# Turning token-shifted rows on TensorE, and copying and splitting them whole

**Profile.** How to read it: one execution, slowest core, us unless ns; L and a number is a source line. 1 busy time by engine, 2 the same in 40 slices (tenths; PEclk the granted TensorE clock), 3 DMA queues, 4 the chain that set the end, 5 groups by cost and what they waited for, 6 DMA issues and landing times. The chain is left out here.

```text
span 601.5 us, 12418 instructions; the slowest of 8 cores (595.5 to 601.5 us)
## 1 busy us (share of the span) xinstructions
PE 527.2 (88%) x4784; PEld 421.1 (70%) x4784; DVE 474.7 (79%) x875; ACT 352.9 (59%) x838; POOL 234.7 (39%) x162
## 2 busy tenths in 40 slices
PE   8759899999937978689999989877799999989895
PEld 7759799999824667456766666666666776666694
DVE  3999999999979787988888866544978888866334
ACT  3617576766542354367767765554557877667423
POOL 3404366342218443555455420224555554511111
PEclk9869899999967898689999989999979999999898
DMA  7493200000002000000000002000100000000001
GB/s 194 119 268 122 106 2 20 2 1 2 2 3 85 3 1 10 18 20 19 19 19 20 1 19 79 2 1 1 28 19 19 19 20 19 20 1 1 1 1 35
DMA packets 13388, 20.17 MB, mean 34 GB/s; under 512 B 3081, under 2 KB 8594, under 8 KB 13330
## 3 DMA queue, kind: packets, MB, share of 16 engines
q1 hardware_dynamic: 13330, 19.38, 11.5%
HBM read 13.81 MB, written 0.52 MB: 24 GB/s over the span
## 5 line engine op out<-in xcount | busy, mean ns | idle before, releaser
L1414 ACT ACTIVATE early<-bank,nmax 128x512 f32<-128x512 f32 (+3 forms) x128 | 66.1, 525 | 81.6 <-PE bank L1045 43.8
L608 PE MATMUL bank<-w,turned 128*128 128x128 f32 x576 | 73.6, 283 | 3.0 <-issue 3.0
L608 PEld LDWEIGHTS bank<-w,turned 128*128 128x128 f32 x576 | 70.7, 199 | 4.1 <-issue 3.1
L745 POOL TENSOR_TENSOR work<-work,sint 128x512 f32<-128x512 f32 x28 | 37.2, 1347 | 89.9 <-ACT work L730 87.7
L1558 DVE TENSOR_REDUCE nmax<-bank 128x2 f32<-128x1024 f32 (+1 forms) x64 | 51.2, 820 | 25.4 <-PE bank L1222 25.1
L461 ACT ACTIVATE turned<-bank,b 128x256 f32<-128x256 f32 x144 | 56.5, 478 | 22.0 <-PE bank L595 22.0
L113 POOL TENSOR_TENSOR nrm<-nrm,minus_half 128x16 f32<-128x16 f32 x16 | 58.8, 3674 | 4.8 <-DVE nrm L754 3.5
L554 POOL TENSOR_TENSOR acc<-acc,ys 128x256 f32<-128x256 f32 x32 | 26.9, 840 | 59.4 <-ACT ys L471 59.2
L1514 POOL TENSOR_TENSOR early<-v,rsum 128x512 f32<-128x512 f32 x16 | 27.2, 1699 | 54.6 <-DVE rsum L1565 54.6
L595 PE MATMUL bank<-xH,w1H 128*128 128x256 f32 x144 | 43.7, 303 | 1.3 <-POOL w1L L105 1.3
L1045 PE MATMUL bank<-early 128*64 128x512 f32 (+3 forms) x256 | 41.5, 445 | 0.2 <-DVE kL L106 0.2
(11 more groups left out here) (275 smaller groups left out, 1495.3 us busy)
## 6 DMA issues: line engine op xcount, KB each, us to landing
v2s<-v SPq DMA_DIRECT2D x30, 130.0 KB, 2.4
w_raw<-in_w SPq DMA_DIRECT2D x3, 768.0 KB, 8.5
w<-in_w SPq DMA_DIRECT2D x3, 768.0 KB, 10.5
early<-early SPq DMA_DIRECT2D x8, 128.0 KB, 2.8
wqkv_raw<-in_wqkv SPq DMA_DIRECT2D x1, 768.0 KB, 4.7
turned<-in_wqkv SPq DMA_DIRECT2D x1, 768.0 KB, 4.7
x<-in_x SPq DMA_DIRECT2D x2, 256.0 KB, 3.9
woT<-in_woT SPq DMA_DIRECT2D x1, 512.0 KB, 9.1
```

The source lines that it names most:

```text
L608: ins = e.matmul(m["bank"][:, 4 + i % 2, n * P:(n + 1) * P], m["hact"][:, i % 2, f, n * P:(n + 1) * P], m["w2"][:, x, f, :], start=(f == 0 ...
L745: return e.tensor_tensor(o[:, :, :, a:a + half], r[:, :, :, half - a:2 * half - a], m["sint"][:, l, :, t % NT, a:a + half].unsqueeze(2).br ...
L1414: ins = e.activation(m["p1"][:, h, KOFF[k]:KOFF[k] + KLEN[k]], m["bank"][:, FS + h, AT[k]:AT[k] + KLEN[k]], ACT.Exp, bias=m["nmax"][:, p % ...
```

**Old kernel.**

| what | value |
|---|---|
| time, median of 3 runs | 602.7 us (602.62 to 614.11) |
| profiled execution's own time | 603.22 us |
| span of the profiled core (core 4) | 601.5 us, 12418 instructions |
| cores' spans | 595.5 to 601.5 us |
| busy: PE, DVE, ACT, POOL | 527.2 (88%), 474.7 (79%), 352.9 (59%), 234.7 (39%) us |
| granted TensorE clock, 226.00 to 230.90 us | 0.50 |
| the same, 233.50 to 243.20 us | 1.00 |
| the same, 246.70 to 254.30 us | 0.50 |
| L985, norm of three tiles on DVE | 0.85 us |
| L988, their scaling, four tiles on DVE | 0.69 us |
| L745 + L760 of `cosines(0)` on DVE end | 241.87 us |
| ACT copies and squares of two banks (L730, L733), from 241.99 us | 2.06 us |

**Task.**

```python
x = x + s * g                                   # first half: chunk attention, gated by the experts
xn = _layernorm(x, axis=-1)
s = _L1_attn_ref(xn, W_qkv, b_qkv, W_o, b_o)    # rms norm, causal softmax attention
g = _silu(_L1_ffn_ref(xn, ...))                 # DEPTH = 2 layers
x = x + s * g

def shift_token(t):
    t1, t2 = jnp.split(t, 2, axis=-1)
    t2 = jnp.pad(t2, ((0, 0), (1, 0), (0, 0)))[:, :-1]
    return jnp.concatenate([t1, t2], axis=-1)

def _layer(x, ...):
    h = shift_token(x)
    q, k, v = jnp.split(h @ wqkv, 3, axis=-1)
    ...                                         # unit vectors, rotation, attention in windows of 64
    x = x + o @ wo
    h = shift_token(x)
    ...                                         # layer norm, gated feed forward
    return x
```

**Patch.** TensorE writes the turned rows with the shift already in them. It turns each tile whole into columns one later, then turns the lower 64 channels alone into the columns where they belong, over what the first lot left there; a matmul of one column with zeros fills column 0 of the upper half. That is 9 operations a sequence in place of 4. The copy and the split are one operation of 128 partitions each, and the memsets of column 0 go. The second and third group of the chunk attention's rows become one group of four tiles. In VectorE's order the norm of that group now stands behind `cosines` of tile 0, and one split of the group behind it.

```diff
-def shifted_high(e, m, s, bank, cols=slice(0, T)):
-    half, end = D // 2, min(cols.stop, T - 1)
-    e.activation(m["hH"][0:half, s, cols], m["bank"][0:half, bank, cols], ACT.Copy)
-    return e.activation(m["hH"][half:D, s, cols.start + 1:end + 1], m["bank"][half:D, bank, cols.start:end], ACT.Copy)
...
+def shifted_turns(e, m, s, bank):
+    half = D // 2
+    e.matmul(m["bank"][half:D, bank, 0:1], m["identb"][:, half:D], m["causal0"][:, 0:1], start=True, stop=True)
+    for n in range(NT):
+        k = P if n < NT - 1 else P - 1
+        e.transpose(m["bank"][:, bank, n * P + 1:n * P + 1 + k], m["xc"][0:k, s * NT + n, :], m["ident"][0:k, 0:k])
+    for n in range(NT):
+        ins = e.transpose(m["bank"][0:half, bank, n * P:(n + 1) * P], m["xc"][:, s * NT + n, 0:half], m["ident"][:])
+    return ins
+
+def shifted_high(e, m, s, bank):
+    return e.activation(m["hH"][:, s, :], m["bank"][:, bank, :], ACT.Copy)
+
+def shifted_low(e, m, s, bank):
+    return split(e, m["hH"][:, s, :], m["hL"][:, s, :], m["bank"][:, bank, :])
...
-    GROUPS = ((0, NT, 6), (NT, TT - 1, 0), (TT - 1, TT, 4))
+    GROUPS = ((0, NT, 6), (NT, TT, 0))
...
@@ TensorE, chunk attention: turn(g) @@
-            for x, name in enumerate(("s1", "xc")):
-                for t in range(first, end):
-                    n = t % NT
-                    ins = e.transpose(m["bank"][:, b + x, n * P:(n + 1) * P], m[name][:, t, :], m["ident"][:])
-                ins.then_inc(z["chunk_nT_in_psum"], 1)
+            for t in range(first, end):
+                n = t % NT
+                ins = e.transpose(m["bank"][:, b, n * P:(n + 1) * P], m["s1"][:, t, :], m["ident"][:])
+            ins.then_inc(z["chunk_nT_in_psum"], 1)
+            shifted_turns(e, m, g, b + 1).then_inc(z["chunk_nT_in_psum"], 1)
...
         project_local(e, m, z, 0, 2, LOCAL_BANK)
         turn(1)
-        turn(2)
...
@@ VectorE, chunk attention, the end of its order @@
-        variances(1)
         lows(0)
         add(TT - 1)
-        variances(2)
+        variances(1)
+        cosines(e, m, z, link, 0, 0)
         norms(1)
-        norms(2)
-        cosines(e, m, z, link, 0, 0)
         lows(1)
-        lows(2)
...
@@ second layer: TensorE and VectorE @@
         for s in range(NB if l else 0):
-            for n in range(NT):
-                ins = e.transpose(m["bank"][:, A + s, n * P:(n + 1) * P], m["xc"][:, s * NT + n, :], m["ident"][:])
-            ins.then_inc(z["xT_in_psum"], 1)
+            shifted_turns(e, m, s, A + s).then_inc(z["xT_in_psum"], 1)
...
-            for part in ("hH", "hL"):
-                e.memset(m[part][D // 2:D, s, 0:1].bitcast(F32), 0.0)
             shifted_low(e, m, s, A + s).then_inc(z["hT_low"], 1)
```

More of the change, by code:

```diff
@@ L911, in highs @@
             e.wait_ge(z["chunk_nT_in_psum"], 2 * g + 2)
-            shifted_high(e, m, s, b + 1, cols).then_inc(z["chunk_nT_high"], 1)
+            shifted_high(e, m, s, b + 1).then_inc(z["chunk_nT_high"], 1)
         exps(0)
@@ L937, in _ @@
         highs(1)
-        highs(2)
     @block.vector
@@ L996, in lows @@
             e.wait_ge(z["chunk_nT_high"], 2 * g + 2)
-            shifted_low(e, m, s, b + 1, cols).then_inc(z["chunk_nT_low"], 1)
-        for s in range(NB):
-            for part in ("hH", "hL"):
-                e.memset(m[part][D // 2:D, s, 0:1].bitcast(F32), 0.0)
+            shifted_low(e, m, s, b + 1).then_inc(z["chunk_nT_low"], 1)
         steps = m["steps"].rearrange("p (c s) (n e r) -> p c s n e r", c=2, n=NT, r=R0)
@@ L1362, in _ @@
             if i == -1 and l == 0:
-                e.wait_ge(z["chunk_nT_low"], 6)
+                e.wait_ge(z["chunk_nT_low"], 4)
                 keep_clock(e, m, FS, WARM_UPS[1])
```

**Effect.** The edit cost 1.0% of the run time.

The changed kernel is slower: 609.0 us against 602.7 us before, a ratio of 1.0105 with a 95% interval of 1.0061 to 1.0148, which is 3.7 to 8.9 us.

A forecast was written before the change was run, and what follows sets the result against it. The prediction took two serial hand-over chains (TensorE turns, ScalarE copies, VectorE splits, TensorE projects) as the bound, not any engine's throughput. It summed 602.7 - 0.2 + 2.3 + 0.4 to about 605.0 us, range 601.6 to 608.0.

The forecast's parts named there:

- The first group was to start its projections 0.2 us earlier: First sequence's hand-over: five more turns add about 1.1 us, one 0.59 us copy and half of 1.39 us of splits go.
- VectorE was said to be level: Second group's hand-over: VectorE's splits end near 244.3 us with or without the change, so VectorE adds no delay.
- `cosines`, norms and scaling were to end at 12.6 us: Second group on VectorE: `cosines` ends near 239.6, then four norms and a 0.69 us scaling end near 241.5 us.
- from the scaling to the last split 2.8 us: Second group's hand-over: scaling ends near 241.5 us, 13 turns take 1.5 us, VectorE's splits end near 244.3.
- TensorE's place in the order: TensorE's `turn(1)` stands before tile 1's projections, so it idles from 236.8 to 241.5; projections start at 243.0 instead of 238.9.
- 1.5 to 4 us, likeliest 2.3, for the hand-over: Second group to local attention: `turn(0)` 1.5 us late, plus up to 2.5 us if the clock falls before the turns.
- The local values' matmuls had been placed behind all four of ScalarE's takes: Local attention: ScalarE's four takes (2.06 us) end near 245.9, and `values(1)` starts there instead of at 243.22.
- 0.4 us for the second layer's start: Second layer: 10 more full-clock operations add 1.1 us before the mixer's matmuls, which had 0.59 us to spare; 0.4 us slower.
- The three terms as written (-0.2, +2.3, +0.4): Forecast's sum over 602.7 us: first group's earlier projections, second group's hand-over delay, second layer's slower start.
- The forecast that the time stays within 2%: Whole kernel: chance 0.97 of staying within 2%, 0.01 of faster and 0.02 of slower by over 2%.
- The way to the other side: Rival: clock stays up, VectorE sets the pace, earlier `cosines` and shorter splits come through; 601.3 us, no chance of its own.

**Why the prediction was wrong.**

The kernel became slower as forecast, but by 6.3 us on the slowest core (609.0 us), where 2.3 us (605.0) and at most 5.3 us (608.0) had been predicted. The main cause of the outcome is in the hand-over from the chunk attention to the local one. With the groups merged and `cosines` put ahead of the norms, but every turn, copy and split as before, the scores of local tile 1 came at 42.3 us after the first turn, 3.3 us later than before (39.05) and no earlier than in the changed kernel (41.8); the cores' median span was 3.7 us over before, of 4.4 for the changed kernel. Merging alone gave 40.5 us, so of the 3.3 us about 1.5 are the merging and 1.8 the order. Putting the order back in the changed kernel gave 40.35 us. The shifted turns aren't needed for this delay; a cost of theirs of about 1 us in the whole isn't excluded, since with them alone in the first group and the second layer six core spans had a median 1.5 us over before.

- **The first group was to start its projections 0.2 us earlier.** At the half clock the split did end 0.1 us earlier (4.46 us after the first turn, against 4.57), but the path was wrong: TensorE's own last output rows, pushed back by the five more turns, now came after it, and the projections started at 4.7 to 5.1 us on four cores, against 4.62 before. On the four others, at the full clock, they started at 3.16. The size swings with the clock by more than the term itself.
- **VectorE was said to be level, its splits ending near 244.3 us either way, which is 15.4 us after the first turn.** This is the step that failed: they ended at 17.2 us on four cores and at 18.8 to 18.9 on four, against 15.3 before. Two of its terms were too small. First, `cosines`, norms and scaling were to end at 12.6 us. They did on the four cores with the full clock; on the others they ended at 14.3 to 14.8, because the first group's projections, and with them the squares, came late. On all eight `cosines` itself took 3.9 to 4.8 us where it had taken 3.3, its 128x16 operation needing 0.8 to 1.7 us beside GpSimd in place of 0.17. (Its start, too, had been put at 236.3, where the squares it needs were there at 236.6.) Second, from the scaling to the last split 2.8 us had been allowed, with 13 turns at the full clock. It took 3.9 to 4.6: the turns ran at a granted clock of 0.50 to 0.69, and the copies behind them left VectorE idle for 1.4 to 1.8 and 1.2 to 1.4 us. The prediction had the half clock, but only in TensorE's part of the sum.
- **TensorE's place in the order was to pass the delay on.** This is borne out in part. In the changed kernel TensorE reached the first local turn last on all eight cores, without idle time, where before it had waited for VectorE; but VectorE, said to be level, was only 0.2 to 0.75 us ahead of it, and with the same groups and order but the old turns VectorE came last, by up to 0.7 us. With the next tile's projections moved ahead of the turns the scores still came at 42.3 us, since TensorE's values then waited for ScalarE, whose order had stayed. So TensorE's order alone doesn't set the delay, and no run here tells its part from ScalarE's and VectorE's.
- **1.5 to 4 us, likeliest 2.3, for the hand-over.** The size was near: 2.8 us, as the median of 2.1 to 2.4 us on the cores with the full clock at first and 3.2 to 4.2 on the others. It was partly luck, as it was added up from two errors of opposite sign. The local values' matmuls had been placed behind all four of ScalarE's takes; before, they started at 243.22 behind the second, and the fourth ended at 244.05, so this was 0.8 us too much. Against that, VectorE's delay had been put at nothing.
- **0.4 us for the second layer's start.** The mechanism (TensorE's own extra operations in front of the mixer's matmuls) was right, the size held only at the full clock: 0.35 us there, 1.1 us at the lower clock, which seven of eight cores had. It then grew: on the five of those seven with a mean clock of 0.92 or more, the first turn to the scores of the last tile took 134.7 to 135.0 us, against 132.9. That 1.9 us hardly shows in the end because on the same five cores the next stretch, to the second feed forward, was 1.6 us shorter (25.4 us against 27.1), with the granted clock at 1.00 in it, where most cores of before had 0.94. With the shifted turns in that layer alone the cores' median span moved by 0.2 us, with the same two differences in it.
- **What the sum left out.** From the first matmul of the first layer's feed forward to the second layer's first turn, all eight cores took 19.1 us before, and six of eight took 20.7 us after, for the same work: the clock fell during nine or more of its matmuls. With the groups merged alone that was six cores of eight, with merging and the new order one, with the order alone put back seven, so no single part of the change is shown to carry it; it goes with where the clock's falls happen to lie. The timeline, core 0 of the changed kernel:

```profile
401.21 0.40 PE L1690 MATMUL bank<-hL,w12H 128*128 128x512 f32 x1
401.45 0.54 PE L1690 MATMUL bank<-hH,w12H 128*128 128x512 f32 x1
401.78 0.63 PE L1690 MATMUL bank<-hH,w12L 128*128 128x512 f32 x1
...
404.77 0.48 PE L1690 MATMUL bank<-hL,w12H 128*128 128x512 f32 x1
405.09 0.40 PE L1690 MATMUL bank<-hH,w12H 128*128 128x512 f32 x1
```

  Together, hand-over 2.8 us, this clock term, which brings the delay of the second layer's first turn to 3.8 us, and about 0.2 us behind it, the median core is 4.0 us later in the traces and 4.4 over all executions. The slowest core is 6.3 us later. Two of the profiled cores (6 and 7) had the late hand-over (scores at 43.2 and 43.0 us) and the longer feed forward both, and began the second layer 5.5 to 5.6 us after the median of before; that would account for most of it, but the two executions that gave 609.0 us have no trace, so it isn't shown.

The three terms as written (-0.2, +2.3, +0.4) give 605.2 us, which was rounded to 605.0. The forecast that the time stays within 2% held. The way to the other side (clock up, VectorE's shorter work coming through) came true on none of the traced cores: where the clock was up at first, the scores were still 2.1 us late or more.

**What to carry to other kernels.**

Before two groups are merged, ask what the smaller one was overlapping: here three tiles' norms hid the last tile's wait for GpSimd, and one group of four cost 1.5 us to the scores although it had fewer instructions. When an operation is moved ahead of the head of a chain (norm, turn, copy, split) to fill a wait, look whether the same engine stands at the chain's end; if it does, the filler would have to go into the round trip, not ahead of it; no run here tried that. Price a chain that crosses an idle TensorE at the half clock on every engine behind it: the 13 turns took 2.8 us so, against 1.6. And before the end of one engine's work is taken as the end of a wait, look what else stands in the other engine's order: the first group's split came 0.1 us earlier, and the projections behind it up to 0.5 later.

**What the runs showed of the hardware.**

- Four norms of 128x128 on VectorE took 1.11 us with GpSimd in its power operation and 2.61 us while GpSimd ran memsets and a two-input rotation; a 128x16 operation took 0.17 us in quiet and 0.82 to 1.68 us beside memsets and the same rotation.
- GpSimd's power operation took 0.73 us for 128x2 elements, 1.33 for 128x6, 1.64 for 128x8 and 3.27 for 128x16.
- The same start of the second layer took 3.79 us at a granted clock of 1.00 and 5.34 us at 0.68, in one kernel and one execution: a core's clock moved this stretch by more than the change did.
- A turn of 128x128 in fp32 started every 0.11 us at the full clock and every 0.21 us at half, whether it had 128 or only 64 columns of weights (the whole turns and those of the lower 64 channels): turning half the channels costs as much as turning all.
